# Relational graph attention layer: source rows turned by TensorE in transposing mode as the first writes of a PSUM bank, and VectorE's additions to the node sums alternating with its other operations

## The edit

In a ROWS group, the four products that turn the gathered rows now come first in the bank, in transposing mode (`is_transpose=True`), and the first of them starts the bank. The relations' and destinations' products accumulate on them. So the wait for the gathered rows now stands ahead of the relations' products. On VectorE, `hots` and `prepare` become generators that yield after each operation, and `add_sums` takes one of these operations after each of its four additions: the two of `prepare(q + 2)`, and, where the next turn is ROWS, the three of the next `hots`, which are then made a turn earlier. What is left of them runs after the fourth addition.

```diff
@@ -1313,9 +1297,12 @@
                     dve.wait_ge(f.row_in[r], 32 * (q // REL_HOTS + 1))
                     if q >= REL_HOTS:
                         dve.wait_ge(f.rel_values, q - REL_HOTS + 1)
-                    for half in range(2):
-                        compare_row(nc, c, f.rel_hot_t[:, r, half], f.edge_row[0:HALF_RELS, r, 1], half)
-                    compare_row(nc, c, f.onehot_t[:, r], f.edge_row[:, r, 0]).then_inc(f.hots_ready, 1)
+                    compare_row(nc, c, f.onehot_t[:, r], f.edge_row[:, r, 0])
+                    yield
+                    compare_row(nc, c, f.rel_hot_t[:, r, 0], f.edge_row[0:HALF_RELS, r, 1], 0)
+                    yield
+                    compare_row(nc, c, f.rel_hot_t[:, r, 1], f.edge_row[0:HALF_RELS, r, 1], 1).then_inc(f.hots_ready, 1)
+                    yield
 
             def prepare(q, k):
                 at = q * GROUP - CHUNK_AT[k]
@@ -1325,13 +1312,15 @@
                 nc.vector.tensor_tensor(f.onehot[:, q % HOT_RING], c.iota[:, 0:P].unsqueeze(1).to_broadcast([P, GROUP, P]),
                                         c.dst_local[:, s:s + GROUP].unsqueeze(2).to_broadcast([P, GROUP, P]),
                                         ALU.is_equal).then_inc(f.onehot_ready, 1)
+                yield
                 dve.wait_ge(f.values_in[q % REL_LOADS], 16 * (q // REL_LOADS + 1))
                 dve.wait_ge(f.exps_ready, 2 * k + 2)
                 rows = f.loaded[:, q % REL_LOADS, :, 0:D].rearrange("p u (h k) -> p u h k", h=H8)
                 nc.vector.tensor_tensor(rows, rows, f.shares[:, at:at + GROUP, 0:H8].unsqueeze(3).to_broadcast(
                     [P, GROUP, H8, D // H8]), ALU.mult).then_inc(f.weighted_ready, 1)
-
-            def add_sums(q):
+                yield
+
+            def add_sums(q, beside):
                 windows = group_windows(nc, c, dve, q)
                 for u in range(GROUP):
                     n = q * GROUP + u
@@ -1340,14 +1329,24 @@
                         dve.wait_ge(f.added, n)
                     nc.vector.tensor_tensor(c.acc[:, windows[u], :], c.acc[:, windows[u], :],
                                             f.stages[n % len(f.stages)][:, 0:REL_WIDTH], ALU.add).then_inc(f.added, 1)
-
-            hots(0)
+                    next(beside, None)
+                drain(beside)
+
+            def drain(parts):
+                for _part in parts:
+                    pass
+
+            drain(hots(0))
             chain(nc.vector.memset(c.acc[:], 0.0))
+            made = 1
             for k in range(N_CHUNKS + 1):
                 first, last_one = (chunk_groups(k - 1)[0], sum(chunk_groups(k - 1)) - 1) if k else (0, 0)
-                for kind, q in relational_order(k):
+                turns = relational_order(k)
+                for i, (kind, q) in enumerate(turns):
                     if kind == ROWS:
-                        hots(q + 1)
+                        if q + 1 == made:
+                            drain(hots(made))
+                            made += 1
                         dve.wait_ge(f.sloped_ready, q + 1)
                         leaky = f.leaky[:, q % 2]
                         nc.vector.tensor_tensor(leaky, leaky, f.pre[q % 2], ALU.max).then_inc(f.leaky_ready, 1)
@@ -1357,11 +1356,13 @@
                                                 ALU.add).then_inc(f.values_ready, 1)
                     elif kind == SUMS:
                         if q == first:
-                            prepare(q, k - 1)
-                            prepare(q + 1, k - 1)
-                        add_sums(q)
-                        if q + 1 < last_one:
-                            prepare(q + 2, k - 1)
+                            drain(prepare(q, k - 1))
+                            drain(prepare(q + 1, k - 1))
+                        beside = [prepare(q + 2, k - 1)] if q + 1 < last_one else []
+                        if i + 1 < len(turns) and turns[i + 1][0] == ROWS and turns[i + 1][1] + 1 == made:
+                            beside.append(hots(made))
+                            made += 1
+                        add_sums(q, itertools.chain(*beside))
                     else:
                         relational_softmax_vector(nc, c, f, dve, chain, k - 1, q)
 
@@ -1375,16 +1376,19 @@
                         pe.wait_ge(f.hots_ready, q + 1)
                         if q >= 2:
                             pe.wait_ge(f.logits_out, q - 1)
+                        pe.wait_ge(f.gathered[q % REL_ROWS], 16 * GROUP * (q // REL_ROWS + 1))
+                        for u in range(GROUP):
+                            nc.tensor.matmul(in_bank(pre, u, P), f.rows[:, q % REL_ROWS, u, 0:D], c.ident[:],
+                                             is_transpose=True, start=u == 0, stop=False, skip_group_check=True)
                         for b in range(2):
                             for part in range(3):
-                                nc.tensor.matmul(pre, z_parts[part][:, b, 0:D], f.rel_hot_t[:, r, b], start=b + part == 0, stop=False)
-                        pe.wait_ge(f.gathered[q % REL_ROWS], 16 * GROUP * (q // REL_ROWS + 1))
+                                nc.tensor.matmul(pre, z_parts[part][:, b, 0:D], f.rel_hot_t[:, r, b], start=False, stop=False,
+                                                 skip_group_check=True)
                         for u in range(GROUP):
-                            nc.tensor.matmul(in_bank(pre, u, P), f.rows[:, q % REL_ROWS, u, 0:D], c.ident[:], start=False, stop=False)
                             for part in range(3):
                                 last = nc.tensor.matmul(in_bank(pre, u, P), dst_parts[part][:, windows[u], :],
                                                         in_bank(f.onehot_t[:, r], u, P), start=False,
-                                                        stop=u == GROUP - 1 and part == 2)
+                                                        stop=u == GROUP - 1 and part == 2, skip_group_check=True)
                         last.then_inc(f.pre_ready, 1)
                         if q:
                             pe.wait_ge(f.values_ready, q)
```

More of the change, by code:

```diff
@@ L19 @@
+import itertools
 import numpy as np
```

## The program it belongs to

```python
P1, P2, P3 = (P_w[:D], P_w[D:2 * D], P_w[2 * D:])        # D = 128
hP1 = h @ P1
hP2 = h @ P2
zP3 = z @ P3                                             # 200 relations
pre_edge = hP1[dst] + hP2[src] + zP3[edge_type]
attn_e = leaky(pre_edge) @ y_w                           # 8 heads
m_e = segment_max(attn_e, dst, num_segments=n)
...
w_e = e_e / denom[dst]
t_e = hWc[src] + zWc[edge_type]
agg_e = segment_sum(w_e[:, :, None] * t_e.reshape(-1, H, HD), dst, num_segments=n)
```

## The kernel as it stood

| what | value |
|---|---|
| time, median of 3 | 3362.49 us (3358.73 to 3365.8) |
| profiled execution | 3361.62 us, span 3359.8 us |
| TensorE (PE) busy in the span | 2089.3 us, 62% |
| VectorE (DVE) busy | 2004.4 us, 60% |
| GpSimd (POOL) busy | 1645.1 us, 49% |
| ScalarE (ACT) busy | 654.6 us, 19% |
| mean granted TensorE clock | 0.731 of full speed |
| ROWS and SUMS of the first layer | 170 us to 1121 us after the span's start |
| in it L1383 PE, 128x128 f32, two records to a product | 832 records, 186.8 us, 308 ns mean |
| in it L1341 DVE, the additions to `acc` | 416 records, 213.4 us, 513 ns mean |

### Profiler output for the unedited kernel

One profiled execution on the slowest core, in us unless ns is written; L12 is line 12 of the kernel. 1 busy time (PEld: TensorE's weight loads), 2 busy tenths in 40 slices (PEclk: granted clock), 3 DMA queues, 4 the chain that ended last, 5 costly groups with the idle time before them and its releaser, 6 DMA issues. The chain is left out here.

```text
span 3359.8 us, 51237 instructions
## 1 busy us (share of the span) xinstructions
PE 2089.3 (62%) x15301; PEld 1663.1 (50%) x15301; DVE 2004.4 (60%) x4751; ACT 654.6 (19%) x1544; POOL 1645.1 (49%) x1676
## 2 busy tenths in 40 slices
PE   3399899998886634457476342462557634665664
PEld 2288677776664523356465332452443323554552
DVE  5444676777767570447577612353578625687876
ACT  0111453544535320000000200000005511111101
POOL 0077445444220017777772077777730177777710
PEclk9699999999986755555556655675678756787877
DMA  1377555555442214456453043553533645665540
GB/s 34 102 196 205 146 162 162 146 148 150 123 117 73 72 47 127 117 152 177 125 165 105 17 120 81 146 150 89 143 108 142 259 136 151 188 187 169 179 141 20
DMA packets 348355, 443.17 MB, mean 132 GB/s; under 512 B 50484, under 2 KB 262690, under 8 KB 344130
## 3 DMA queue, kind: packets, MB, share of 16 engines
q1 hardware_dynamic: 281538, 274.50, 26.4%
q0 software_dynamic: 66560, 165.39, 19.0%
HBM read 330.30 MB, written 109.40 MB: 131 GB/s over the span
## 5 line engine op out<-in xcount | busy, mean ns | idle before, releaser
L779 POOL DMA_INDIRECT rows<-gat_table,idx_src x832 | 817.3, 982 | 466.9 <-issue 247.5
L1256 POOL DMA_INDIRECT rows<-rel_src_table,idx_src x416 | 415.9, 1000 | 540.5 <-DMA stash<-rows 268.7
L729 DVE TENSOR_TENSOR acc<-acc,psum 128x136 f32 (+1 forms) x1248 | 370.7, 297 | 169.0 <-DVE acc L729 42.7
L707 PE MATMUL psum<-rows,wide_a 128*128 128x136 f32 x1664 | 359.1, 382 | 53.1 <-issue 27.6
L707 PEld LDWEIGHTS psum<-rows,wide_a 128*128 128x128 f32 x1664 | 311.6, 272 | 64.5 <-issue 35.0
L931 POOL DMA_INDIRECT x_nodes<-typed_table,idx_typed x212 | 203.8, 961 | 216.3 <-DMA h_t_spill<-h_t 152.0
L1341 DVE TENSOR_TENSOR acc<-acc,psum 128x344 f32 x416 | 213.4, 513 | 123.1 <-PE psum L1411 69.1
L886 PE MATMUL psum<-dst_parts,onehot_t 128*128 x2496 | 255.8, 178 | 35.6 <-issue 17.0
L602 PE MATMUL psum<-ident,h_nodes 128*104 128x128 f32 (+3 forms) x80 | 20.0, 417 | 405.5 <-DVE h_nodes L860 391.2
L1409 PE MATMUL psum<-loaded,wide_a 128*128 128x144 f32 x832 | 217.1, 360 | 75.6 <-DVE acc L1341 48.7
L886 PEld LDWEIGHTS psum<-dst_parts,onehot_t 128*128 128x128 bf16 x2496 | 214.5, 104 | 90.6 <-issue 42.9
(11 more groups left out here) (396 smaller groups left out, 3971.0 us busy)
## 6 DMA issues: line engine op xcount, KB each, us to landing
wide_a<-hot_rows SPq DMA_DIRECT2D x208, 256.0 KB
stash<-rows SPq DMA_DIRECT2D x104, 256.0 KB
loaded<-stash SPq DMA_DIRECT2D x104, 256.0 KB
hot_rows<-wide_a SPq DMA_DIRECT2D x104, 256.0 KB
onehot_t<-hot_t_rows SPq DMA_DIRECT2D x208, 128.0 KB
typed_table<-ring SPq DMA_DIRECT2D x25, 1024.0 KB, 3.9
edge_row<-dst_rows SPq DMA_DIRECT2D x104, 128.0 KB
edge_row<-relation_rows SPq DMA_DIRECT2D x104, 128.0 KB
```

The source lines that it names most:

```text
L707: last = nc.tensor.matmul(f.stages[n % len(f.stages)][:, (u % 2) * f.width:(u % 2 + 1) * f.width], f.onehot[:, q % HOT_RING, u, :], f.valu ...
L729: nc.vector.tensor_tensor(c.acc[:, windows[u], :], c.acc[:, windows[u], :], f.stages[n % len(f.stages)][:, (u % 2) * f.width:(u % 2 + 1) * ...
L779: nc.gpsimd.indirect_dma_start(out=rows[:, q % GAT_RING, u, 0:GAT_ROW], out_offset=None, in_=table[:, :], in_offset=bass.IndirectOffsetOnA ...
L1256: nc.gpsimd.indirect_dma_start(out=f.rows[:, r, u, :], out_offset=None, in_=table[:, :], in_offset=bass.IndirectOffsetOnAxis(ap=c.idx_src[ ...
```

## Forecast, written ahead of the run

The prediction took TensorE to bound the changed stage, with GpSimd's gathers setting the first chunk's new pace. Its terms, 12 + 43 + 8 = 63 us less, gave 3299 us, between 3272 and 3332 us.

## Timing with the edit

Faster: a run takes 2.5% less time than it did.

The changed kernel takes 3278.97 us (3277.65 to 3287.52) against 3364.14 us of the kernel before beside it: 85.2 us less, ratio 0.9753, 95% interval 0.9731 to 0.9775. The forecast was 3299 us, 3272 to 3332 us.

The account below looks back on a forecast made before the run.

Parts of the forecast that it names:

- the forecast side: Whole kernel: faster by over 0.2%, chance 0.93; within 0.2% had 0.03, slower 0.04.
- The term for VectorE's alternation: VectorE's additions: alternation removes gaps of about 0.2 us, 46.2 us in all; only 8 us counted as gain.
- The two terms for TensorE's shorter group: ROWS groups on TensorE: 12 us gained over 26 groups of the first chunk, 43 us over the other 78.
- The turned product's price: Turning a step's rows on TensorE: 0.115 us instead of 0.28 us each, about 0.66 us less a group.
- strongest other side: Delayed additions hold up banks, transposes lower the mixed chunks' clock from 0.97 to 0.85: about 3380 us; slower had chance 0.04.
- A limit that did not bind: First chunk: GpSimd's gathers, 1.25 us each, four to a group, set 5.0 us a group where TensorE alone needs 4.81.

## Review

### Why the prediction was right, and which terms were mis-sized

The time lay in the forecast range and on the forecast side; the centre, 3299 us, was 20 us too high. Two errors of opposite sign stand behind it. The term for VectorE's alternation, 8 us, was between a third and a quarter of what the alternation brought, 23 us alone and 33 us on top of the rest. The two terms for TensorE's shorter group, 12 + 43 = 55 us, were too large: alone it brought 46.6 us. That they partly cancelled was luck.

**Main cause.** The change has two parts: on TensorE the source rows are turned first in the bank and in transposing mode; on VectorE the additions to `acc` alternate with the operations of `prepare` and `hots`. With TensorE's part alone the kernel took 3312.25 us against 3358.82 us, 46.6 us less; with VectorE's part alone 3336.09 us, 22.7 us less; with both 3278.97 us against 3364.14 us, 85.2 us less. TensorE's gain is mostly the transposing mode: with the same new order of products and ordinary f32 products the kernel took 3346.76 us, so the mode is worth 34.5 us there and the order 12.1 us. VectorE's gain comes from the two operations of `prepare` between the additions. They fill gaps of VectorE, whose pace sets most of the time once there are additions (87 us less of additions made the kernel 73.9 us faster), and they shorten TensorE's waits, at a mean granted clock of 0.94 instead of 0.90 there.

**The turned product's price held.** The prediction read from four transposes of the softmax that a product in transposing mode costs 0.115 us, against 0.28 us for the ordinary f32 one, and made 0.66 us a group (four steps of 128 edges) of it. Four such products now take 0.47 us from start to next start, and the group's pitch at full clock went from 5.50 to 4.93 us. The 0.57 us is a little less, mainly as the first of the four had cost 0.23 us before and not 0.28 us. The page "TensorE: Matmul & The Clock Gate" of the Trainium skill says under "Terms" that the mode is 4x faster for FP32. The measurement here differs and decides: 0.98 us for four ordinary products in a row, 0.47 us for four in the mode, 2.1 times.

**TensorE's gain in the part with additions was counted too high.** The prediction took TensorE to bound the whole stage and counted 43 of 51 us for the 78 groups behind the first chunk. With TensorE's part alone only 23.5 us were gained from the first addition on, in an execution that was 8 us above its kernel's median. TensorE was busy 38.1 us less there, but 14.6 us came back as idle time, most of it waits for `leaky`, which VectorE makes: they rose from 5.8 to 21.7 us; in the changed kernel they are 10.8 us.

**That the clock would suffer from transposes did not come.** The prediction's strongest other side was a lower granted clock and banks held up by later additions. From 190 to 290 us, in the first chunk, where TensorE is busy 49.3 of each 50 us, the granted clock is 1.00 with four transposes in each group as without; in the part with additions it was 0.89 with TensorE's part alone and 0.90 before. The same page of the Trainium skill says under "Part 4: PE-mode transpose" that full clock doesn't engage for such products, which don't count as busy in the same way; no run here has a stretch of transposes long enough to show it, and at 0.47 us in 4.93 us they cost no clock. Nor did the additions hold banks up for longer: TensorE's longest wait for one fell from 1.1 to 0.5 us. The prediction also took the clock of the part with additions to be 0.97, from one window of 60 us; its mean was 0.90, so there was clock to win back, and the change brought it to 0.94.

**A limit that did not bind.** The prediction let GpSimd's gathers, 1.25 us each and four to a group, hold the first chunk to 5.0 us a group and its gain to 12 us. The steady gathers do come each 1.25 us, 5.01 us a group, but they start at 158 us and run ahead. The last gather of the second group was issued at 166.92 us, and TensorE took that group at 175.47 us, 8.5 us later; for the last group of the chunk it was 287.28 and 293.71 us, 6.4 us. So the 24 groups at 4.93 us used up 24 x 0.08 = 2 us of the lead, and the rows, which need part of it to land, were always there: after the first group TensorE waited for no gather. From the start of the second group on, 26 groups took 143.0 us before and take 128.1 us now, 14.9 us less. Before the first addition, 33 groups in, 19.7 us were gained: 32 x 0.57 = 18.2 us, and 1.4 us by which the second group had already started earlier.

**The term that was mis-sized most: VectorE's alternation.** The prediction counted 8 us, from the part of TensorE's 40.6 us of waits for additions that it held to be on the path. Alone it measured 22.7 us, and on top of TensorE's part 33 us between the two medians, 3312.25 and 3278.97 us (35 us by the ratios). Two things were left out. First, VectorE is itself the limit where SUMS turns, the ones with the additions, follow each other. Timeline of VectorE in the last part of the kernel before, where only SUMS are left:

```profile
1090.71 0.68 DVE L1325 TENSOR_TENSOR wide_a<-iota,dst_local 128x512 f32<-128x512 f32 x1
1091.31 0.69 DVE L1331 TENSOR_TENSOR loaded<-loaded,shares 128x512 f32<-128x512 f32 x1
1091.91 0.51 DVE L1341 TENSOR_TENSOR acc<-acc,psum 128x344 f32 x1
1092.63 0.51 DVE L1341 TENSOR_TENSOR acc<-acc,psum 128x344 f32 x1 [0.21 <-DVE acc L1341]
1093.35 0.51 DVE L1341 TENSOR_TENSOR acc<-acc,psum 128x344 f32 x1 [0.21 <-DVE acc L1341]
1094.08 0.51 DVE L1341 TENSOR_TENSOR acc<-acc,psum 128x344 f32 x1 [0.21 <-DVE acc L1341]
1094.51 0.68 DVE L1325 TENSOR_TENSOR wide_a<-iota,dst_local 128x512 f32<-128x512 f32 x1
```

and the same with the change:

```profile
1011.97 0.68 DVE L1312 TENSOR_TENSOR wide_a<-iota,dst_local 128x512 f32<-128x512 f32 x1
1012.58 0.51 DVE L1330 TENSOR_TENSOR acc<-acc,psum 128x344 f32 x1
1013.00 0.68 DVE L1319 TENSOR_TENSOR loaded<-loaded,shares 128x512 f32<-128x512 f32 x1
1013.60 0.51 DVE L1330 TENSOR_TENSOR acc<-acc,psum 128x344 f32 x1
1014.32 0.51 DVE L1330 TENSOR_TENSOR acc<-acc,psum 128x344 f32 x1 [0.21 <-DVE acc L1330]
1015.04 0.51 DVE L1330 TENSOR_TENSOR acc<-acc,psum 128x344 f32 x1 [0.21 <-DVE acc L1330]
1015.47 0.68 DVE L1312 TENSOR_TENSOR wide_a<-iota,dst_local 128x512 f32<-128x512 f32 x1
```

A group's pitch went from 1094.51 - 1090.71 = 3.80 us to 3.50 us: a dependent addition starts 0.72 us after the one before, an independent operation 0.43 us after it, so one put between them uses 0.3 us that were lost. Second, the wait comes back as clock. Timeline of TensorE in the kernel before, at the ends of two SUMS turns, 20 us apart:

```profile
605.32 0.51 PE L1409 MATMUL psum<-loaded,wide_a 128*128 128x144 f32 x2 [1.03 <-DVE acc L1341]
605.67 0.25 PE L1411 MATMUL psum<-rel_hot,onehot_b 128*128 128x200 bf16 x1
605.83 2.58 PE L1380 MATMUL psum<-rel_hot_t,z_part 100*128 100x512 bf16 x6
...
625.41 0.51 PE L1409 MATMUL psum<-loaded,wide_a 128*128 128x144 f32 x2 [1.03 <-DVE acc L1341]
625.76 0.25 PE L1411 MATMUL psum<-rel_hot,onehot_b 128*128 128x200 bf16 x1
625.91 1.45 PE L1380 MATMUL psum<-rel_hot_t,z_part 100*128 100x512 bf16 x6
```

After the first wait of 1.03 us, six products that take 1.46 us at full clock took 2.58 us, and the granted clock of 600 to 610 us was 0.83. After the second, as long, they kept full clock. From 340 to 1120 us of this execution, 22 such groups of six products come directly behind a wait of 1.0 us or more for an addition: 7 were slow (over 1.6 us), 15 were not. So a single wait of this length does not settle it; what the traces show is how often it happens. Of the groups of six that the timelines show whole in the stage after 340 us, 16 of 73 were slow before, 17 of 71 with TensorE's part alone, 10 of 73 with VectorE's part alone and 6 of 71 with both. With the alternation no wait of TensorE's products for an addition is longer than 0.5 us in the part with additions. VectorE's part alone took 16.0 us off TensorE's busy time with unchanged products, at a granted clock of 0.93 instead of 0.90, and 7.6 us off its idle time: two thirds of its gain come as busy time. A part of these 16.0 us may be waits that fall within the records of the f32 products of the SUMS; the relations' products, ahead of which TensorE is hardly idle, give 120.5 - 114.0 = 6.5 us of them.

The direction of this cause was shown by shortening VectorE's work alone: with TensorE's part in and additions of 144 instead of 344 columns, 87 us less of additions, the kernel took 3238.32 us, 73.9 us below TensorE's part alone, and the granted clock of the part with additions went from 0.89 to 0.96 though TensorE had the same products. So from the first addition on, VectorE's pace sets most of the time. How the alternation's gain divides between VectorE's own gaps and TensorE's clock is not shown.

**What in the alternation matters.** The two operations of `prepare` between the additions. With the hot matrices left in their old turn the kernel took 3275.29 us, ratio 0.9750 (0.9734 to 0.9766) against 0.9753 (0.9731 to 0.9775) for the change as made.

**What stays open.** The two parts alone add to 69 us and together give 85 us. By the ratios the rest is 0.0033, 11 us, with an uncertainty of the same size; taking the mode out of the changed kernel (3320.56 us, 45 us slower by the ratios) against taking it out of TensorE's part alone (38 us) does not settle it either. The profiled executions lean to a mutual help: the stage ends 42.0 us earlier with TensorE's part, 25.2 us with VectorE's and 85.3 us with both. But that is one execution each, and those of TensorE's part alone spread over 15 us. The order of products alone gave 12.1 us, interval 6 to 15 us, where its pitch explains 7 us; in its profiled execution 1.3 us more lie in an earlier start of the second group, and the rest stays open.

### What to carry to other kernels

Turning f32 data by a product with the identity cost half in transposing mode here (0.47 against 0.98 us for four), and it can be the first write of a PSUM bank on which other products accumulate. Where an engine makes dependent additions one behind the other, put independent work of the same engine between them; read its worth not from the wait of the other engine alone, but also from the granted clock after that wait, and from the stretches where the adding engine itself is the limit. Before a slower engine is counted as the limit of a stage, subtract the lead with which it enters the stage. And read the clock of a stage from its whole length, not from one window.

### What the runs showed of the hardware

- Four f32 transposes of 128x128 in transposing mode took 0.47 us from start to next start, the same four as ordinary f32 products 0.98 us. Each record is about 273 ns long in both, so the length of the records shows nothing of this; the mode has one record to a product, the ordinary product two.
- Waits of about 1 us in a TensorE that is otherwise full can cost clock, but not each does: of 22 groups of six products directly behind one, 7 ran below full clock (one in 2.58 us instead of 1.46 us, in a stretch of mean clock 0.83) and 15 at it. With no such wait longer than 0.5 us the mean clock of the part with additions was 0.93 to 0.94 instead of 0.89 to 0.90.
- An addition of 344 columns to `acc` behind another on VectorE came each 0.72 us, with a 514 ns record. An independent operation started 0.43 us after the addition before it, so 0.3 us of each such pair were free for it: a group of four additions and two other operations went from 3.80 to 3.50 us.
